# All lists of steps of a convolution, attention and feed-forward kernel ordered anew, with other unread matmuls on TensorE

**Profile.** The page is one execution under the profiler, slowest core; times in us unless marked ns, Lnnn a source line. Parts: engine busy times, 40 slices in busy tenths (PEclk is TensorE's granted clock), DMA queues, the critical chain, the costliest instruction groups (busy, mean ns, idle before and its releaser), DMA issues.

```text
span 252.9 us, 5361 instructions; the slowest of 8 cores (248.2 to 252.9 us)
## 1 busy us (share of the span) xinstructions
...
## 2 busy tenths in 40 slices
PE   7687999999999999999999998998999999999991
...
DVE  5779994997798988999985999544555743668771
ACT  2254345667350336331425323454354221657991
POOL 8155000354003130221504000001344540334733
PEclk9975558999999999999999999999999999999999
...
GB/s 152 234 113 9 3 1 0 3 0 1 3 0 22 191 64 158 238 118 206 194 102 213 95 0 0 11 200 138 3 4 3 3 0 0 3 0 1 57 83 54
DMA packets 28135, 16.95 MB, mean 67 GB/s; under 512 B 25646, under 2 KB 26889, under 8 KB 28061
## 3 DMA queue, kind: packets, MB, share of 16 engines
...
## 4 chain that ended last, share of the span: by engine, by line
PE 82%; DVE 6%; issue 5%; ACT 2%; DMA 2%; POOL 2%; POOLq 0%; DVEq 0%; ACTq 0%
PE bank L808 32%; PE bank L897 6%; PE bank L884 6%; PE bank L788 6%; PE bank L954 5%; PE bank L754 4%; PE bank L770 3%; PE bank L701 3%; PE bank L864 3%; PE bank L970 2%; PE bank L961 2%; DMA x<-in_x 2%; DVE gst L1209 2%; PE bank L987 1%; PE bank L843 1%
## 5 line engine op out<-in xcount | busy, mean ns | idle before, releaser
L651 POOL TENSOR_TENSOR qkl<-pl,qkh 128x465 f16<-128x465 f32 x18 | 21.1, 1188 | 88.8 <-ACT qkh L1009 88.8
L808 PE MATMUL bank<-qkh,wch 128*98 128x419 f16 x156 | 34.9, 353 | 0.0
L808 PE MATMUL bank<-qkh,wcl 128*98 128x419 f16 x156 | 34.3, 348 | 0.0
L808 PE MATMUL bank<-qkl,wch 128*98 128x419 f16 x156 | 33.5, 348 | 0.1
L808 PEld LDWEIGHTS bank<-qkh,wch 128*98 128x98 f16 x156 | 19.2, 128 | 9.3 <-issue 1.5
L808 PEld LDWEIGHTS bank<-qkl,wch 128*98 128x98 f16 x156 | 19.1, 126 | 9.1 <-issue 1.2
L808 PEld LDWEIGHTS bank<-qkh,wcl 128*98 128x98 f16 x156 | 18.8, 126 | 8.6 <-issue 0.8
L1009 ACT ACTIVATE ah<-bank 100x392 f16<-100x392 f32 x24 | 11.3, 494 | 27.5 <-PE bank L864 27.5
L1012 ACT ACTIVATE z_sb<-bank,sc 96x432 f32<-96x432 f32 (+1 forms) x21 | 12.8, 627 | 15.3 <-PE bank L884 15.0
L954 PE MATMUL bank<-w1t 96*128 96x384 bf16 x92 | 19.4, 325 | 0.0
L884 PE MATMUL bank<-ah,ring 100*128 100x48 f16 x392 | 17.7, 184 | 1.2 <-issue 1.2
...
## 6 DMA issues: line engine op xcount, KB each, us to landing
...
```

Source lines behind the costliest of these rows:

```text
L651: e.tensor_tensor(qkl[:, k, :], pl[:, k, :], qkh[:, k, :], ALU.subtract).then_inc(qk_log, 1)
L808: last = e.matmul(conv_out(h, k), wt[:, weight(k, part), y * 2 * NO:(y + 1) * 2 * NO], rhs, start=(FIRST_TERM[h, k] == step and y == 0), s ...
```

**Starting point.**

| | before |
|---|---|
| device time, median of 3 runs (range) | 255.24 us (254.28 to 255.7) |
| the profiled execution, time | 254.77 us |
| its span on the slowest core | 252.9 us |
| spans of the 8 cores | 248.2 to 252.9 us |
| mean granted TensorE clock of the cores | 0.944 to 0.965 |
| busy: TensorE / VectorE / ScalarE / GpSimd | 94% / 74% / 44% / 28% |

**Task.**

```python
# layer 0, x: (8, 96, 56, 56)
v = _gn(x)                                   # group norm: 32 groups of 3 channels
qkv = einsum('oc,bchw->bohw', w_qkv, v) + b_qkv
attn = conv7x7(concat(q * scale, k), w_dm) + b_dm + bias_table   # per head: 64 -> 49 channels, 3 heads
attn = softmax(attn, over the 49)
out = sum_i shifted(v_pad, i) * attn[i]      # 7x7 neighbourhood of each pixel
x = x + (w_proj @ out + b_proj)
# layer 1, tokens t: (8, 3136, 96)
t = t + _L1_attn_ref(_ln_t(t), Wqkv, bqkv, Wff, bff)   # linear: y = (q k^T) v, 6 heads of 16
t = t + _L1_ffn_ref(_ln_t(t), W1, b1, W2, b2)          # 96 -> 384 -> 96, operands rounded to 8 bits
```

**Change tried.** It orders the lists of all four engines anew. Of the functions only `spin`, `qsum`, `wsum` and the first memset change: the unread matmuls read a tile of ones on 128 rows (before: a float16 tile of 128 rows at the beginning, the 96-row image at the seam), wait for other things, and write other banks. The number of unread matmuls: `spin` begin 18 to 17, `raw` 11 to none, `early` none to 6, `seam` 27 to 19, `value` 6 to none; `fill` 31 to 5; `warm` 92 to 43.

```diff
 PE_STEPS
-spin 18 begin; spin 4 raw; wqk 0; wqk 1; mean; var; sums; spin 7 raw; raw 0 1; raw 0 0; wsum; qsum;
-raw 0 3; raw 0 2; w 0 1; w 0 0; raw 1 0; vt; val 0; val 1; val 2; w 1 0; c 0 0 1 lh; c 0 0 0 hh;
-c 0 0 1 hh; c 0 0 0 hl; w 1 1; c 0 0 0 lh; c 0 0 1 hl; c 0 1 1 hh; val 3; w 2 1; c 0 1 0 hl; w 2 0;
...
-c 2 6 0 hl; spin 8 seam; lt 8; pt 7 1; lt 9; spin 8 seam; spin 6 seam; pt 8 0; pt 8 1; lt 10; lt 11;
-pt 9 1; pt 9 0; spin 5 seam; vs 1; vs 0; spin 2 value; spin 2 value; pt 10 0; vs 2; vs 3; pt 10 1; vs 4;
...
-gram 1; gt 2; vs 18; proj 5; gt 3; tt 4; vs 19; vs 20; tt 5; gram 2; proj 6; gt 4; gram 3; tt 6; fill 4;
-fill 12; gram 4; fill 4; fill 6; gram 5; gram 6; fill 1; chain 0; warm 3; chain 1; warm 3; chain 2; gt 5;
...
+spin 3 begin; spin 2 begin; spin 2 begin; spin 4 begin; spin 1 begin; spin 3 begin; spin 2 begin; mean;
+wqk 0; wqk 1; var; sums; spin 1 early; spin 2 early; qsum; wsum; raw 0 0; raw 0 1; spin 3 early; raw 0 2;
+raw 0 3; w 0 1; vt; w 0 0; val 1; val 0; val 3; val 2; raw 1 0; w 1 0; val 5; val 4; c 0 0 1 lh;
+c 0 0 0 hh; c 0 0 0 hl; w 1 1; c 0 0 1 hh; c 0 0 0 lh; c 0 0 1 hl; c 0 1 0 hh; c 0 1 0 lh; w 2 1;
...
+prep 6; lt 8; lt 9; pt 7 1; spin 7 seam; spin 5 seam; spin 2 seam; pt 8 0; prep 7; pt 8 1; lt 11; lt 10;
+pt 9 0; pt 9 1; spin 5 seam; vs 0; vs 1; vs 2; vs 3; vs 4; pt 10 0; vs 5; proj 0; pt 11 0; pt 10 1; vs 6;
...
+tt 5; proj 6; gram 2; gram 3; tt 6; fill 4; gt 3; warm 3; warm 2; gt 4; warm 3; gram 4; gram 5; fill 1;
+gt 5; gram 6; warm 3; chain 0; gt 6; chain 1; warm 2; chain 2; chain 3; warm 2; warm 2; attn 0; warm 2;
...
 ACT_STEPS
-wqs 0; wqs 1; wqs 2; abs; flat; xn 2; vsq; raw 0 0; raw 0 1; xn 3; raw 0 2; raw 0 3; wch 0 0; vscale;
+wqs 0; wqs 1; wqs 2; abs; flat; xn 3; vsq; xn 2; vscale; raw 0 0; raw 0 1; raw 0 2; raw 0 3; vt; vout 1;
...
 DVE_STEPS
-fill; ones; bs 0; bs 1; bs 2; bs 3; ag0; gn 0; gn 1; gn 2; sc 0; gn 3; sc 1; sc 2; gn 4; xn 1; xn 0;
-comb 1 mA; xf 0 G 0; zs 0; zs 1; comb 1 cA; vpow; vback; zs 2; zs 3; bias 1; xf 0 P 0; xf 0 G 1; xf 0 Z 0;
+fill; ones; bs 0; bs 1; bs 2; bs 3; ag0; gn 0; gn 1; gn 2; sc 0; gn 3; sc 1; sc 2; gn 4; xn 0; xn 1; zs 0;
+zs 1; comb 1 mB; vpow; comb 1 mA; xf 0 G 0; zs 2; comb 1 cA; comb 1 cB; xf 0 P 0; xf 0 G 1; comb 2 mB;
...
 POOL_STEPS
-mhalf; const exw; pow_gn; pow_v 0; pow_v 1; tap 0; pow_z; ql 0 3; const ph; const cent; const bfr; const mask; tap 1;
-const identb; ql 0 4; ql 0 5; ql 0 6; ql 1 0; ql 1 1; ql 1 2; ql 1 5; ql 1 3; ql 1 6; ql 1 4; ql 2 0;
+const edges; const identb; const ph; pow_v 0; pow_v 1; pow_z; tap 0; ql 0 3; ql 0 4; tap 1; ql 0 5; ql 1 1;
+ql 0 6; const mask; ql 1 0; ql 1 2; ql 1 3; ql 1 4; ql 2 0; ql 1 5; ql 1 6; ql 2 1; ql 2 5; ql 2 2; ql 2 4;
...
-            def spin(count, where):
-                if where == "begin":
-                    e.wait_ge(fill_ok, 1)
+            def spin(count, where, n=None):
+                e.wait_ge(fill_ok, 1)
+                bank = PS[7]
+                if where == "early":
+                    e.wait_ge(wqk_ok, max(A["wqs", m] for m in range(3)))
...
                 elif where == "seam":
+                    bank = PS[0]
                     conv_released(e, *PRODUCTS[-3])
...
-                if where in ("seam", "value"):
-                    e.wait_ge(xb_ok, 1)
-                    left, right = x1_high[:, 0:128], x1_high[:, 0:512]
-                else:
-                    left, right = h16[:, 0, 0:128], ones16
-                for n in range(count):
-                    e.matmul(spin_ps[where][:, 0:512], left, right, start=True, stop=True)
+                for _ in range(count):
+                    e.matmul(bank[:, 0:512], ones_high[:, 0, :], ones_high.to_broadcast([128, 4, 128]), start=True, stop=True)
...
             def fill():
-                e.memset(ones16, 1.0).then_inc(fill_ok, 1)
+                e.memset(ones[:, :], 1.0).then_inc(fill_ok, 1)
```

More of the change, by code:

```diff
@@ L86 @@
 PE_STEPS = """
-spin 18 begin; spin 4 raw; wqk 0; wqk 1; mean; var; sums; spin 7 raw; raw 0 1; raw 0 0; wsum; qsum;
-raw 0 3; raw 0 2; w 0 1; w 0 0; raw 1 0; vt; val 0; val 1; val 2; w 1 0; c 0 0 1 lh; c 0 0 0 hh;
-c 0 0 1 hh; c 0 0 0 hl; w 1 1; c 0 0 0 lh; c 0 0 1 hl; c 0 1 1 hh; val 3; w 2 1; c 0 1 0 hl; w 2 0;
-c 0 1 0 hh; val 5; c 0 1 1 hl; val 4; c 0 1 1 lh; c 0 1 0 lh; c 0 2 1 hh; c 0 2 0 hh; raw 1 1; w 3 1;
-w 3 0; c 0 2 1 lh; c 0 2 0 hl; c 0 2 1 hl; c 0 2 0 lh; prep 0; w 4 0; c 0 3 1 hh; c 0 3 0 lh; raw 1 2;
@@ L107 @@
-pt 9 1; pt 9 0; spin 5 seam; vs 1; vs 0; spin 2 value; spin 2 value; pt 10 0; vs 2; vs 3; pt 10 1; vs 4;
-proj 0; vs 5; vs 6; pt 11 1; vs 7; spin 2 value; pt 11 0; proj 1; vs 9; vs 8; tt 0; vs 11; tt 1; vs 10;
-proj 2; vs 12; vs 13; gt 0; proj 3; vs 14; tt 2; vs 15; vs 16; gt 1; fill 4; vs 17; tt 3; proj 4; gram 0;
-gram 1; gt 2; vs 18; proj 5; gt 3; tt 4; vs 19; vs 20; tt 5; gram 2; proj 6; gt 4; gram 3; tt 6; fill 4;
-fill 12; gram 4; fill 4; fill 6; gram 5; gram 6; fill 1; chain 0; warm 3; chain 1; warm 3; chain 2; gt 5;
@@ L112 @@
[L112 to L116, removed]
@@ L117 @@
-warm 2; warm 2; hid 4 2; out 3; xqt 5; warm 2; warm 2; warm 2; xqt 6; warm 2; hid 5 0; warm 2; hid 5 1;
-warm 2; warm 2; out 4; warm 2; hid 5 2; hid 6 0; warm 2; hid 6 1; warm 2; hid 6 2; warm 2; out 5; warm 2;
-warm 2; out 6;
+spin 3 begin; spin 2 begin; spin 2 begin; spin 4 begin; spin 1 begin; spin 3 begin; spin 2 begin; mean;
+wqk 0; wqk 1; var; sums; spin 1 early; spin 2 early; qsum; wsum; raw 0 0; raw 0 1; spin 3 early; raw 0 2;
+raw 0 3; w 0 1; vt; w 0 0; val 1; val 0; val 3; val 2; raw 1 0; w 1 0; val 5; val 4; c 0 0 1 lh;
@@ new lines @@
+c 0 0 0 hh; c 0 0 0 hl; w 1 1; c 0 0 1 hh; c 0 0 0 lh; c 0 0 1 hl; c 0 1 0 hh; c 0 1 0 lh; w 2 1;
+c 0 1 1 hl; c 0 1 1 lh; w 2 0; c 0 1 0 hl; c 0 1 1 hh; c 0 2 1 hh; c 0 2 1 lh; c 0 2 0 hh; raw 1 1; w 3 0;
+w 3 1; c 0 2 0 lh; c 0 2 1 hl; c 0 2 0 hl; c 0 3 1 hh; c 0 3 0 hl; val 6; c 0 3 0 hh; prep 0; w 4 1;
+c 0 3 1 hl; raw 1 2; c 0 3 1 lh; w 4 0; c 0 3 0 lh; raw 1 3; c 0 4 0 hh; c 0 4 0 lh; c 0 4 1 lh; w 5 0;
+prep 1; c 0 4 1 hl; prep 2; w 5 1; c 0 4 0 hl; w 6 0; c 0 4 1 hh; c 0 5 0 hh; c 0 5 0 hl; c 0 5 0 lh;
@@ new lines @@
+c 0 5 1 lh; c 0 5 1 hh; c 0 5 1 hl; c 0 6 0 lh; prep 3; c 0 6 0 hl; raw 2 0; c 0 6 0 hh; c 1 0 1 hh;
+c 1 0 0 hl; c 1 0 1 hl; c 1 0 1 lh; c 1 0 0 lh; c 1 0 0 hh; c 1 1 1 hh; c 1 1 1 hl; c 1 1 1 lh; c 1 1 0 hh;
+raw 2 1; c 1 1 0 hl; lt 1; c 1 1 0 lh; c 1 2 0 lh; lt 0; prep 4; c 1 2 0 hh; raw 2 2; c 1 2 1 hh;
+c 1 2 1 lh; c 1 2 0 hl; raw 2 3; c 1 2 1 hl; c 1 3 0 hh; c 1 3 0 lh; c 1 3 1 lh; c 1 3 0 hl; c 1 3 1 hh;
+lt 3; c 1 3 1 hl; c 1 4 0 lh; c 1 4 0 hh; c 1 4 1 hh; pt 0 0; c 1 4 1 hl; c 1 4 0 hl; lt 2; pt 0 1;
@@ new lines @@
+c 1 4 1 lh; c 1 5 0 hh; c 1 5 1 hl; c 1 5 0 lh; c 1 5 0 hl; c 1 5 1 hh; c 1 5 1 lh; c 1 6 0 lh; c 1 6 0 hh;
+c 1 6 0 hl; c 2 0 1 hh; c 2 0 0 hl; c 2 0 1 lh; c 2 0 0 lh; c 2 0 0 hh; pt 1 1; c 2 0 1 hl; pt 1 0;
+c 2 1 1 hl; c 2 1 0 hh; c 2 1 0 lh; lt 4; c 2 1 0 hl; c 2 1 1 hh; c 2 1 1 lh; pt 2 1; c 2 2 0 hh;
+c 2 2 0 lh; lt 5; lt 6; c 2 2 1 hh; c 2 2 1 lh; pt 2 0; c 2 2 0 hl; c 2 2 1 hl; c 2 3 1 hl; c 2 3 1 lh;
+pt 3 0; lt 7; prep 5; c 2 3 0 hh; pt 3 1; c 2 3 0 lh; c 2 3 1 hh; c 2 3 0 hl; c 2 4 1 hh; c 2 4 1 lh;
@@ new lines @@
+c 2 4 0 lh; pt 4 0; c 2 4 0 hh; c 2 4 1 hl; pt 4 1; c 2 4 0 hl; c 2 5 1 hl; pt 5 0; c 2 5 0 hh; c 2 5 0 lh;
+pt 5 1; pt 6 0; c 2 5 0 hl; c 2 5 1 lh; c 2 5 1 hh; pt 7 0; c 2 6 0 hl; c 2 6 0 lh; c 2 6 0 hh; pt 6 1;
+prep 6; lt 8; lt 9; pt 7 1; spin 7 seam; spin 5 seam; spin 2 seam; pt 8 0; prep 7; pt 8 1; lt 11; lt 10;
+pt 9 0; pt 9 1; spin 5 seam; vs 0; vs 1; vs 2; vs 3; vs 4; pt 10 0; vs 5; proj 0; pt 11 0; pt 10 1; vs 6;
+vs 7; proj 1; pt 11 1; vs 8; vs 9; tt 0; vs 10; tt 1; vs 11; proj 2; vs 12; vs 13; gt 0; vs 14; proj 3;
@@ new lines @@
+tt 2; vs 15; vs 16; gt 1; proj 4; vs 17; tt 3; vs 18; proj 5; tt 4; vs 20; gram 0; vs 19; gram 1; gt 2;
+tt 5; proj 6; gram 2; gram 3; tt 6; fill 4; gt 3; warm 3; warm 2; gt 4; warm 3; gram 4; gram 5; fill 1;
+gt 5; gram 6; warm 3; chain 0; gt 6; chain 1; warm 2; chain 2; chain 3; warm 2; warm 2; attn 0; warm 2;
+cent 0; attn 1; warm 2; warm 2; cent 1; xqt 0; attn 2; hid 0 1; warm 2; hid 0 0; attn 3; xqt 1; cent 2;
+hid 0 2; hid 1 0; hid 1 1; cent 3; attn 4; out 0; warm 1; warm 1; hid 1 2; xqt 2; cent 4; hid 2 0; xqt 3;
@@ L120 @@
+attn 5; hid 2 1; out 1; hid 2 2; hid 3 1; hid 3 0; cent 5; hid 3 2; attn 6; xqt 4; out 2; hid 4 0; hid 4 1;
+warm 2; cent 6; warm 2; warm 2; hid 4 2; xqt 5; warm 1; warm 1; hid 5 0; warm 1; warm 1; hid 5 1; warm 2;
+out 3; warm 1; hid 5 2; warm 2; warm 1; out 4; xqt 6; hid 6 0; hid 6 2; hid 6 1; out 5; out 6;
 """
 ACT_STEPS = """
-wqs 0; wqs 1; wqs 2; abs; flat; xn 2; vsq; raw 0 0; raw 0 1; xn 3; raw 0 2; raw 0 3; wch 0 0; vscale;
-wch 0 1; vt; vout 0; vout 1; qh 0 0; vout 2; wch 1 0; qh 0 1; wch 1 1; ib; wch 2 1; vout 3; vhi 1; qh 0 2;
@@ L124 @@
[L124 to L133, removed]
@@ L134 @@
-relu 1; h 1 1; xq 2; h 2 0; relu 2; h 1 2; sq 4; y 0; xq 3; h 2 2; h 2 1; sq 5; h 3 1; xq 4; y 1; h 3 0;
```

(46 more changed lines are left out.)

38 lines of the change are left out of this document (26 added, 12 removed).

**Estimate beforehand.** TensorE, busy 94% of the span, was taken to bound the kernel where the change acts. The sum was 255.2 - 1.8 - 1.5 - 2.1 = 249.8 us, with a range of 245.5 to 256.0 us.

**Effect.** Change in run time: -3.7%.

The changed kernel takes 245.99 us (median of 4 runs, 243.49 to 247.12), the kernel before 255.03 us beside it. The ratio is 0.9633, 95% interval 0.9597 to 0.9668: 9.0 us faster, where the terms of the forecast add up to 5.4 us. The profiled execution took 246.05 us, and its slowest core, 7, spans 244.1 us; the other seven span 238.9 to 240.9 us. In some executions the cores of one die show a lower clock and take longer: the ratios leave such executions out, the medians in us do not, and the profiled executions of the changed kernel without its early matmuls and with 92 warming ones were such.

The account below looks back on a forecast made before the run.

Parts of the forecast that it names:

- the covered wait: Front: three unread matmuls replace TensorE's 2.13 us wait for ScalarE, and may keep the clock up for part of the stretch.
- The first convolution step 1.8 us earlier: Front: raw product 0 0 first and earlier scales start the convolution at about 32.5 us instead of 34.30, saving 1.8 us.
- Of 5.7 us of slow convolution 1.5 us come back: Convolution's start, at half clock until 40.0 us: at most half of 5.7 us returns if the clock stays up; 1.5 taken.
- The doubt that the matmuls behind the wait are the same: Front: the following matmuls (64 columns of weights, transposes of 49 rows) are unchanged, so only 1.5 us was taken.
- VectorE, nearly full, allows little more: Front: VectorE, nearly full between 20 and 40 us, allows little beyond the first convolution step 1.8 us earlier.
- the value products are moved and not added: Ahead of the convolution: six value products, three more than before, are moved and not added; no term in the sum.
- Nothing counted for the seam and behind it: Seam and before the chain: shorter fillings remove work that stood in waits for VectorE and GpSimd; nothing counted.
- The tail passes on a fifth of 10.3 us: Tail: 49 of 92 warming matmuls go, 10.3 us of TensorE; a fifth, 2.1 us, reaches the time.
- The other side, a fall of the clock in the tail: Tail: fewer warming matmuls drop the clock to 1.2 GHz, adding about 6 us, ending at 258 us; slower given 0.21.

**Why the prediction was right, and where it fell short.**

The direction and the range (245.5 to 256.0 us) held. The gain was 9.0 us where 5.4 us were forecast, so the sum hit the range with two of its steps wrong and several gains counted at nothing. The measured outcome has one main cause in two parts, and a smaller one in the tail.

- TensorE's clock, at 1.2 GHz from 20 to 40 us in the slowest core before, is at 2.4 GHz by 21.5 us in all eight cores of the changed kernel and holds through the convolution. In the old order this is worth 3.2 us at the end of the convolution.
- The new order ends the convolution 4.1 us earlier from the same first step at full clock, and the stretch from there to the first value sum, the seam, is 1.2 us shorter.
- With 49 warming matmuls fewer the tail is 2.4 us shorter.

Neither the covered wait nor the new order kept the clock up in all cores by itself. With only TensorE's wait covered, in the old order, the kernel took 254.94 us, as before; in the new order without the six unread matmuls around its first raw products it took 251.11 us, where both together took 245.99 us. With all of the new order up to the first value sum, but the old lists behind it, it took 249.23 us: 3.2 us of the gain are from the value sums and the tail.

**The first convolution step 1.8 us earlier, by raw product 0 0 read first and the scales set earlier.** Right in direction, too small, and partly by another cause. It went from 34.3 to 31.1 us at the slowest cores. The old order reached 30.8 us in a core at full clock, with the wait covered, because the raw, weight and value matmuls ahead of it ran faster too. The forecast let the clock help only in the convolution.

**Of 5.7 us of slow convolution 1.5 us come back.** This step failed, in its size and in its place. No core of the changed kernel was below full clock in the convolution. The price of the half clock in the old order, with the wait covered, is 3.2 us: in a core at full clock the convolution ends at 144.0 us, in one at half clock at 147.2 us. But a core that fell only at 26 us and did its first convolution steps at half clock ended at 143.9 us. So the loss came from the stretch ahead of the convolution, and it overlaps with the step above: together the two were forecast at 3.3 us, and that this is near the 3.2 us of the clock is luck. In the new order a fall seems to cost more. Without the six unread matmuls at its raw products, two cores that fell before 25 us ended the convolution at 144.6 and 144.8 us, where one of the same die that did not fall ended at 140.6 us; in the old order one that fell at 22 us ended at 144.3 us, 0.3 us later than the one that did not fall. The doubt that the matmuls behind the wait are the same had ground: with the wait covered in the old order, two of the eight cores stayed at half clock and four fell again. But the same matmuls ran at full clock in all eight cores of the changed kernel. The Trainium skill, "TensorE: Matmul & The Clock Gate", section "What's actually happening", says that "the default state is throttled, and activity releases the throttle". The trace agrees in part: in the changed kernel the clock rose while TensorE worked, but in the kernel before TensorE was busy 4.66 to 5.00 of each 5 us from 20 to 40 us and the clock stayed at half.

**VectorE, nearly full, allows little more, and the value products are moved and not added.** The first half held for the front: the new order at full clock has its first convolution step no earlier (30.7 us, median) than the old order at full clock (30.8 us). The second half is a term put at nothing that failed. The three more value products ahead of the convolution, 2.5 us, left a stage in which TensorE is full and went where it had waits. From the same first step the old order ends the convolution at 144.0 us and the new one at 139.9 us, with 100.9 us of VectorE work in both; TensorE has 3.0 us less to do and 1.2 us less idle time. This is read from the traces; moving the three products alone was not tried.

**Nothing counted for the seam and behind it.** This failed too. The seam shrank from 11.6 to 10.4 us. VectorE is busy nearly all of it in both (10.85 and 9.93 us): it had 0.9 us less left to do when the convolution ended. That fewer unread matmuls stood there had no part: in the old order 8 fewer left the seam at 11.6 to 11.7 us in six cores, and in the other two the clock fell and it took 13.2 us. In the value sums unread matmuls did stand in the way: six put back into the new order cost 1.4 us, and in the old order ten fewer brought the stage from 36.9 to 35.6 us. The rest of the way to 34.1 us goes to the order; its parts were not taken apart.

**The tail passes on a fifth of 10.3 us (2.1 us).** Nearly right. The tail took 37.5 instead of 39.9 us. Making the 43 warming matmuls 92 again cost 3.4 us from the last value sum on, a third of the 10.3 us of TensorE time of 49 matmuls.

**The other side, a fall of the clock in the tail.** It did not come, but the danger was real: the old order with as many warming matmuls from the chain on (32) and fewer unread ones before it fell to half clock between 204 and 210 us in all cores, and took 264.13 us. A fall came elsewhere. In the value sums one core went to half clock behind a wait of 1.4 us that its neighbours also had, and took 38.8 us where others took 34.1 to 35.7. Three of the four executions have one core 2.5 us or more behind the next; the fourth has none and took 243.49 us. With six unread matmuls put back there none fell in the profiled execution, but the time stayed at 246.43 us, as other cores were then the slowest. How many of four executions have such a core is chance, and it moves the median.

Open: what makes the clock fall in one core and not in the next at the same wait, and whether the place of the warming matmuls alone keeps the tail at full clock.
